# Five of twelve weight slices turned by DMA instead of by TensorE, at the seam of two stages

### Which function is being tuned?

```python
# x: (32, 128, 512); each of the 32 samples picks one of 64 condition matrices
cond = einsum('bsd,bdh->bsh', x, W[cat]) + b[cat][:, None, :]
a    = act_qdq(cond)                       # one scale over the whole tensor: max|cond| / 32767
up   = act_qdq(a @ lpbq_dequant(w_up).T)   # w_up, w_gate: (1536, 512), 4-bit blocks of 32
gate = act_qdq(a @ lpbq_dequant(w_gate).T)
gate = act_qdq(gate * fixed_qdq_u16(sigmoid(gate)))
o    = act_qdq(gate * up)
out  = x + o @ lpbq_dequant(w_down).T
```

### What was edited?

ACT issues ten DMA transposes (five slices, a high and a low part each) straight from wparts to wt_gate, behind its last copy of the condition stage. PE's transposes of these slices and ACT's copies of them are gone from the first gate chunk; in their place PE waits for the DMA of a slice before the tile that uses it, and ACT waits for the same semaphore ahead of its tile copies 1 to 5.

```diff
+        wgate_turned = [sem(f"wgate_turned{n}") for n in range(WSLICES - TURNED)]
...
@@ scalar engine, after the last chunk of the condition stage
+            for n in range(TURNED, WSLICES):
+                act.wait_ge(w_low, n + 1)
+                for h in range(2):
+                    act.dma_start(wt_gate[:, h, :, n * P:(n + 1) * P], wparts[:, n, h, :], transpose=True)\
+                        .then_inc(wgate_turned[n - TURNED], 16)
+
             for n in range(2):
                 copy_wt(n)
             act.wait_ge(kx_made, 1)
@@ scalar engine, gate_chunk
                 for n in range(NT):
+                    if first and 1 <= n <= WSLICES - TURNED:
+                        act.wait_ge(wgate_turned[n - 1], 32)
                     copy_tile(i, n, first, gate_dram, 0)
-                    if first and n < WSLICES - TURNED:
-                        copy_wt(TURNED + n)
@@ tensor engine, gate_chunk
                 for n in range(NT):
-                    if first:
+                    if first and n < TURNED:
                         pe.wait_ge(w_copied, max(n + 1, len(TURN_BANKS) if n >= 2 else 0))
+                    elif first:
+                        pe.wait_ge(wgate_turned[n - TURNED], 32)
                     tile_matmul(i, i, n, wt_gate, first)
-                    if first and n < WSLICES - TURNED:
-                        turn_w(TURNED + n)
```

### What does the profiler show before the change?

One profiled execution on the slowest core, in us unless ns is written; L12 is line 12 of the kernel. 1 busy time (PEld: TensorE's weight loads), 2 busy tenths in 40 slices (PEclk: granted clock), 3 DMA queues, 4 the chain that ended last, 5 costly groups with the idle time before them and its releaser, 6 DMA issues.

```text
span 966.4 us, 13027 instructions
## 1 busy us (share of the span) xinstructions
PE 890.5 (92%) x4712; PEld 478.1 (49%) x4712; DVE 655.9 (68%) x771; ACT 423.2 (44%) x448; POOL 3.0 (0%) x12
## 2 busy tenths in 40 slices
PE   8999999999999999999999999970059999999998
PEld 7999994444444444444444444430024444444443
DVE  2349869655667455288998799559977777775511
ACT  1112325223223232398897862239865545444000
POOL 0000000000000000000000000000000000000000
PEclk9999999999999999999999999995569999999999
DMA  8999972643574433789999545999977899987221
GB/s 330 377 406 323 323 247 99 173 154 123 176 255 131 130 120 122 231 328 421 416 393 374 206 173 213 425 420 358 418 300 265 300 334 347 344 312 287 87 87 65
DMA packets 81587, 255.89 MB, mean 265 GB/s; under 512 B 32082, under 2 KB 32082, under 8 KB 77458
## 3 DMA queue, kind: packets, MB, share of 16 engines
q1 hardware_dynamic: 46066, 198.72, 55.0%
q10 hardware_dynamic: 35488, 56.77, 16.8%
HBM read 175.51 MB, written 73.66 MB: 258 GB/s over the span
## 4 chain that ended last, share of the span: by engine, by line
PE 90%; DMA 6%; ACT 3%; DVE 1%; issue 1%; ACTq 0%; POOL 0%; SPq 0%; DVEq 0%
PE bank L739 17%; PE bank L740 17%; PE bank L741 17%; PE bank L686 12%; PE bank L774 7%; PE bank L776 7%; PE bank L775 7%; DMA up_ring<-up_scratch 3%; PE bank L672 2%; ACT umag L635 2%; PE wt_bank L774 1%; PE bias_bank L774 1%; PE wt_bank L775 1%; PE wt_bank L776 1%; PE bias_bank L775 1%; PE bias_bank L776 1%
## 5 line engine op out<-in xcount | busy, mean ns | idle before, releaser
L550 ACT ACTIVATE stage<-bank 128x512 f32<-128x512 f32 x192 | 112.3, 594 | 224.8 <-PE bank L741 173.6
L774 PE MATMUL bank<-wt_down,o_even 128*128 128x512 f16 x192 | 74.0, 385 | 66.0 <-DVE o_even L1207 66.0
L998 DVE TENSOR_REDUCE tile_max<-stage 128x1 f32<-128x1536 f32 (+1 forms) x62 | 108.4, 1748 | 34.8 <-ACT stage L550 31.7
L739 PE MATMUL bank<-xq_head,wt_up 128*128 x336 | 127.4, 379 | 1.0 <-ACT stage L550 1.0
L739 PE MATMUL bank<-xq_head,wt_gate 128*128 (+1 forms) x336 | 127.4, 379 | 0.3 <-DVE xq_head L985 0.3
L740 PE MATMUL bank<-xq_head,wt_up 128*128 x336 | 127.3, 379 | 0.0
L741 PE MATMUL bank<-xq_head,wt_up 128*128 x336 | 127.3, 379 | 0.0
L740 PE MATMUL bank<-xq_head,wt_gate 128*128 (+1 forms) x336 | 127.3, 379 | 0.0
L741 PE MATMUL bank<-xq_head,wt_gate 128*128 (+1 forms) x336 | 127.3, 379 | 0.0
L686 PE MATMUL bank<-xt,w_ring 128*128 128x128 f32 x1024 | 121.8, 278 | 0.1
L686 PEld LDWEIGHTS bank<-xt,w_ring 128*128 128x128 f32 x1024 | 119.4, 195 | 0.4 <-issue 0.4
(11 more groups left out here) (164 smaller groups left out, 1285.2 us busy)
## 6 DMA issues: line engine op xcount, KB each, us to landing
up_ring<-up_scratch SPq DMA_DIRECT2D x60, 768.0 KB, 7.1
w_ring<-in_L_cond_W_dram SPq DMA_DIRECT2D x32, 1024.0 KB, 6.6
gate_scratch<-stage ACTq DMA_DIRECT2D x32, 768.0 KB, 3.4
gate_ring<-gate_scratch SPq DMA_DIRECT2D x32, 768.0 KB, 9.1
up_scratch<-stage ACTq DMA_DIRECT2D x32, 768.0 KB, 7.7
product_scratch<-prod_ring SPq DMA_DIRECT2D x19, 768.0 KB, 7.9
back_ring<-product_scratch SPq DMA_DIRECT2D x19, 768.0 KB, 12.7
gate_even<-gate_scratch SPq DMA_DIRECT2D x16, 768.0 KB, 7.7
```

Of the source, the lines that this page charges most:

```text
L550: nc.scalar.activation(stage[:, q % 2, n % PIECE_TILES, :], psum[n % BANKS][:, :], ACT.Copy)\
L739: nc.tensor.matmul(bank[:, :], w_hi, x_hi, start=(k == 0), stop=False)
L774: nc.tensor.matmul(bank, o_hi, wt_down[:, 0, k, :], start=(k == 0), stop=False)
L998: V.tensor_reduce(tile_max[:, side, bass.ds(Q * i + q, 1)], stage[:, q % 2, :, :].rearrange("p t c -> p (t c)"), AX.X, ALU.max, apply_abso ...
```

### How fast was the old version?

| | before |
|---|---|
| median of 3 runs | 966.4 us (965.96 to 967.84) |
| profiled execution: time, span | 968.2 us, 966.4 us |
| PE busy | 890.5 us (92%) |
| DVE busy | 655.9 us (68%) |
| ACT busy | 423.2 us (44%) |
| mean DMA rate | 265 GB/s |

### Did it help?

Slower: a run takes 0.81% more time than it did.

| | before | after |
|---|---|---|
| median of 4 runs | 966.79 us (965.96 to 967.84) | 974.44 us (973.93 to 976.5) |
| ratio, with its 95% interval | | 1.0081 [1.0068, 1.0094] |
| profiled execution: time, span | 968.2 us, 966.4 us | 976.5 us, 974.7 us |
| PE busy | 890.5 us | 891.1 us |
| ACT busy | 423.2 us | 418.6 us |

The account below looks back on a forecast made before the run. PE was taken to bound the kernel from the first gate chunk on, so delays there arrive whole: +9.2 (ACT) - 0.5 (DVE) - 2.25 (PE) = +6.4 us, predicted 973 us, range 969 to 979.

Parts of the forecast that it names:

- ACT's hold: At the handover to the gate stage, issuing ten DMA transposes brings ACT to its first copy 9.2 us late.
- codes that DVE makes in the wait: DVE's share of the first gate tile's codes is done during the wait, returning about half a microsecond.
- PE's removed transposes: Between the gate tiles, five times eight PE transposes go, giving PE back 5 x 0.45 = 2.25 us.
- PE alone sets the end from the first gate chunk on: From the first gate matmul PE hardly waits, so any delay or saving there reaches the kernel's end one to one.
- Ten issues at half a pair each: In ACT's stream before its first two copies: a pair held ACT 3.24 us, so ten issues take 16.2 us.
- a short gap: Within a pair of issues on ACT; if it recurs less often, an issue costs nearer 1.3 us, sum about +3.
- the issue is not the transfer: Issuing on ACT is not free, a pair holding it 3.24 us, while the slices land long before they are needed.
- PE's clock: During PE's wait before the first gate tile; if the clock falls, the sum is +10 us or more.
- The transposed slices land long before tile 7: In the gate stage, the slices turned by DMA are in place long before tile 7 needs them.
- issues might run ahead without holding ACT: ACT's first copy stays at 141.0, only PE's 2.25 us remain, 964.2 us; chance of faster 0.06.

Follow-up runs that it names:

- the kernel with four issues: The changed kernel with only slices 10 and 11 turned by DMA, issued on ACT, and slices 7 to 9 by PE as before; 1.0004 [0.9988, 1.0020] of before.

### Why was the prediction right, and which of its terms were off?

The main cause: issuing a DMA transpose holds the engine that issues it. Issuing one held ACT for 1.3 to 2.3 us, ten of them for 16.08 us, and ACT had only 7.0 free us between its last copy of x and the first of its copies of turned slices, for which PE's next work waits. That copy came 8.53 us late and PE stood idle for 7.51 us. With the same ten transposes issued by SP the copy was on time and the gate stage 2.23 us shorter than before; with the ten issues put on top of the unchanged kernel it was 8.37 us longer.

Forecast were 973 us in a range of 969 to 979, from a sum of +9.2 for ACT's hold, -0.5 for codes that DVE makes in the wait and -2.25 for PE's removed transposes; measured were 974.44. Point by point:

- That PE alone sets the end from the first gate chunk on, so that a delay at the seam of the two stages arrives whole: it did. 7.71 us at the end of the gate stage, 7.65 us in the times.
- PE is given back its transposes of five slices, 2.25 us: 2.23 us, measured with the issues moved to SP.
- Ten issues at half a pair each, 16.2 us: 16.08 us. The total was right, the picture of one issue was not. The pair that it was read from held ACT for 3.24 us not by a short gap but by one long issue: 1.91 and 1.30 us with 0.03 between them; the pairs of that trace from 170 to 215 us took 2.53 to 3.46 us. Of the ten, three took 2.0 to 2.3 us and seven 1.3 to 1.4. Why some are longer stays open, so that this pair gave the right mean is in part luck.
- That the issue is not the transfer: the issues have a median of 1.34 us, the landings one of 4.7 us. The Trainium skill, "Perfetto Trace Analysis", section "What 'DMA-bound' means", says that the slice on the issuing engine's sequencer track is descriptor generation and not data movement. The trace agrees that it is not the movement; what fills the issue it does not show.
- ACT's first copy 9.2 us late: 8.53 us. This term was sized 0.7 us too large, mostly because the issues were counted from the end of the last copy of x, where they began 0.01 us after its start and ran beside it for 0.6 us.
- Half a microsecond back because DVE's part of the first codes is done in the wait: about 0.2 us. With matmuls that nobody reads put into PE's wait, so that the clock stayed full, ACT's first copy came 16.19 - 7.60 = 8.59 us late and the first gate tile was over 8.37 us late (21.88 us after the start of the last copy of x; in the kernel before 146.92 - 133.41 = 13.51).
- PE's clock was named only as a risk that would take the sum to +10 or more, and the sum of +6.4 has no term for it. This is the step that failed: the granted clock fell to 0.50, 1.2 GHz, in the 7.51 us in which PE had no matmuls, and stayed there to the end of the first gate tile. With 33 matmuls put into that wait it stayed at 1.00 and the gate stage ended 1.58 us sooner. So the clock was part of the ordinary outcome and not of a tail, and a smaller part than the 3.6 us or more that the risk was given. The Trainium skill, "TensorE: Matmul & The Clock Gate", section "Loop structure matters more than you think", sketches a loop in which PE waits for a DMA and runs at half clock after it; the trace agrees on the clock, with 0.50 from 150 to 158 us, though here PE waited for a copy of ACT.
- The transposed slices land long before tile 7, the first that uses one: they did, by 158.0 us at the latest against 173.71. That the transfers themselves cost the time is refuted by the run with SP issuing, which has the same transfers and no loss.
- That issues might run ahead without holding ACT, so that the time falls to 964.2 us: they did not. ACT's idle time of 15.53 us is put down to issue.

That the centre of 973 lay so near is partly luck: the hold was 0.7 too large, the time returned by DVE 0.3 too large, and 1.6 for the clock was missing. 6.4 - 0.7 + 0.3 + 1.6 = 7.6, so the oversized hold made up for part of the missing clock.

### What carries over to other kernels?

Price a DMA by two durations: what it holds on the engine that issues it, and what it needs to land. Ten small transposes, for whose landing nobody waited, made this kernel 7.7 us slower although they gave PE 2.2 us back, because their issuing stood ahead of the one copy that the next stage hung on. Before moving work to a queue, measure the free time of the issuing engine up to its next instruction on the path (7.0 us here: four issues of together 6.20 us fitted, ten did not), or issue from an engine with nothing on the path; issued by SP, the same change made the kernel 1.5 us faster than before (0.5 to 2.5). SP's transposes had all landed there before ACT issued its first; what happens when two engines have transposes under way together was not tried. And where a delay leaves PE idle for several microseconds, give the half clock after it a term of its own in the sum: here 0 to 1.6 us.

### What did the runs show of the hardware that was not expected?

- An issue of the same transpose is not of one length: in the three kernels with ten of them on ACT, the third, fifth and seventh took 2.0 to 2.3 us, the others 1.3 to 1.4. The third to the seventh, from the chain of waits of after:

```profile
137.47 2.04 ACTq L537
139.54 1.38 ACTq L537
140.95 2.23 ACTq L537
143.21 1.30 ACTq L537
144.55 2.27 ACTq L537
```

  On SP, directly behind the w_up load, the first took 4.20 us and the second 2.86. Why these are longer was not tried.
- An issue took 1.34 us and its landing 4.7 us (medians), so the issue is over a quarter of the whole, and moving the issues from ACT to SP was worth 7.71 + 2.23 = 9.9 us at the end of the gate stage. The Trainium skill, "DMA: Bandwidth & Descriptors", section "Issuing engines are not separate DMA queues", says that starting DMAs on several engines saves only the sequencer's time for starting them, usually little beside the DMA itself. Here that time was what the kernel lost, because it stood on the path and the landing did not.
- The half clock had no fixed price: after a wait of 7.51 us it cost 1.58 us on the path, and after one of 7.54 us, in the kernel with the issues on top, nothing, since it ended earlier and PE was waiting for codes meanwhile. And a wait of 2.66 us, ahead of the up stage in the kernel with four issues, was followed by a granted clock of 0.50 too.
